# A graph layer's node stage: the squares of the result ahead of the gates on ScalarE, and x plus beta on GpSimd

## The edit

On ScalarE the squares of the result (`square_result`) move from the end of the round to the place behind tanh, ahead of the first half of the gates. On VectorE `variances` moves from behind the second `low_x` to behind the second `add_sums`. The addition of beta to x leaves VectorE, which read beta from PSUM; GpSimd does it at the end of its round, with beta from SBUF. The copy of beta to PSUM goes.

```diff
-        rows_ps = psum("rows_ps", [P, 2, D])
+        rows_ps = psum("rows_ps", [P, 1, D])
-        gamma_ps, beta_ps = rows_ps[:, 0], rows_ps[:, 1]
+        gamma_ps = rows_ps[:, 0]
@@ GpSimd
+            def add_beta(t):
+                if not t.below(2):
+                    pool.wait_ge(resid_set, t.n - 1)
+                pool.tensor_tensor(x_beta[:, t.slot], x_in[:, t.slot4],
+                                   beta_b[:].unsqueeze(1).to_broadcast([P, ROWS, D]), ALU.add).then_inc(x_beta_set, 1)
...
                 if peeled is None or peeled >= 2:
                     root(t)
+                if live(peeled, 1):
+                    add_beta(t.at(-1))
@@ ScalarE
             act.copy(gamma_ps, gamma_b[:]).then_inc(rows_kept, 1)
-            act.copy(beta_ps, beta_b[:]).then_inc(rows_kept, 1)
...
                 if live(peeled, 1):
                     tanh(t.at(-1))
+                if peeled == 2:
+                    act.wait_ge(spread_clear, 1)
+                if peeled is None or peeled >= 3:
+                    act.wait_ge(var_set, t.n - 2)
+                if live(peeled, 3):
+                    square_result(t.at(-3))
                 if live(peeled, 0):
                     gates(t, 0)
                 if live(peeled, -1):
                     high_x(t.at(1), 0)
-                if peeled == 2:
-                    act.wait_ge(spread_clear, 1)
-                if peeled is None or peeled >= 3:
-                    act.wait_ge(var_set, t.n - 2)
                 if live(peeled, 2):
                     square_state(t.at(-2))
                 if live(peeled, 0):
...
                 if live(peeled, 3):
-                    square_result(t.at(-3))
                     normalise(t.at(-3))
@@ VectorE
-            dve.wait_ge(rows_kept, 2)
+            dve.wait_ge(rows_kept, 1)
...
-            def add_beta(t):
-                dve.tensor_tensor(x_beta[:, t.slot], x_in[:, t.slot4],
-                                  beta_ps.unsqueeze(1).to_broadcast([P, ROWS, D]), ALU.add).then_inc(x_beta_set, 1)
...
                 if live(peeled, 0):
                     add_sums(t, 1)
-                if live(peeled, 1):
-                    add_beta(t.at(-1))
+                if peeled is None or peeled >= 2:
+                    variances(t, peeled)
                 if live(peeled, 0):
                     reset(t, 1)
                 if live(peeled, -1):
                     low_x(t.at(1), 1)
-                if peeled is None or peeled >= 2:
-                    variances(t, peeled)
                 if live(peeled, 1):
                     update(t.at(-1))
```

## The program it belongs to

```python
h = jnp.concatenate([x[row], x[col]], axis=-1)
msgs = silu(h @ W1.T + b1) @ W2.T + b2
agg = segment_sum(msgs, row, n_nodes) / (cnt + 1e-08)
gi = agg @ w_ih.T + b_ih
gh = x @ w_hh.T + b_hh
r = sigmoid(i_r + h_r)
z = sigmoid(i_z + h_z)
n = tanh(i_n + r * h_n)
x_new = (1.0 - z) * n + z * x
mu, var = mean(x_new), var(x_new)
y = gamma * (x_new - mu) / sqrt(var + 1e-05) + beta
out = layernorm(x + y)          # over the 256 features, eps 1e-05
```

## Where the time went without the edit

| | |
|---|---|
| median of 3 runs | 2729.7 us (2728.7 to 2730.14) |
| profiled execution, its own time | 2727.07 us |
| its span | 2725.3 us |
| node stage | from about 1.3 ms to the end |
| four rounds of it, from the start of a shift (L1258) at 2000.63 to that at 2055.26 | 54.63 us |
| busy over the whole span: PE, DVE, ACT, POOL | 82%, 74%, 52%, 52% |
| DVE, one x plus beta (L1216) | 1208 ns |
| DVE, reset product (L1208), low part of x (L1194), half a block each | 687 ns, 680 ns |
| ACT, gates of half a block (L1086) | 1060 ns |
| ACT, square of one row in four (L1091) | 499 ns |
| POOL, difference (L1050), product (L1054), root (L1058) | 2373, 2389, 1743 ns |

### One profiled run, no edit

How to read it: one execution, slowest core, us unless ns; L and a number is a source line. 1 busy time by engine, 2 the same in 40 slices (tenths; PEclk the granted TensorE clock), 3 DMA queues, 4 the chain that set the end, 5 groups by cost and what they waited for, 6 DMA issues and landing times.

```text
span 2725.3 us, 48214 instructions
## 1 busy us (share of the span) xinstructions
PE 2222.1 (82%) x13972; PEld 1910.9 (70%) x13972; DVE 2028.8 (74%) x5181; ACT 1414.7 (52%) x3399; POOL 1406.2 (52%) x950
## 2 busy tenths in 40 slices
PE   4567689999999999986487888878887878788873
PEld 2244478999899998976476776667676667666763
DVE  5977755566566656653288888888888888888896
ACT  1144433333333333331157777777777777777776
POOL 1022245777777777775234444444444444444444
PEclk9999989999999999997799888988898989898886
DMA  8999997777777777776645555555555555555552
GB/s 330 393 393 395 395 392 195 139 141 143 137 138 144 141 136 140 143 132 112 125 170 193 193 191 191 192 192 192 192 192 192 192 192 192 192 192 192 192 193 72
DMA packets 144901, 542.93 MB, mean 199 GB/s; under 512 B 16612, under 2 KB 18918, under 8 KB 132366
## 3 DMA queue, kind: packets, MB, share of 16 engines
q1 hardware_dynamic: 97826, 414.04, 40.1%
q0 software_dynamic: 47040, 128.49, 25.3%
HBM read 259.66 MB, written 282.80 MB: 199 GB/s over the span
## 4 chain that ended last, share of the span: by engine, by line
DVE 27%; issue 12%; ACT 10%; PE 1%; DVEq 1%; ACTq 0%; POOL 0%; DMA 0%; POOLq 0%
ACT squares L1091 7%; DVE resid L1243 6%; DVE rz L1204 5%; DVE new L1222 5%; DVE resid L1234 5%; DVE nxt_lo L1194 2%; ACT nxt_hi L1078 2%; DVE cand L1213 1%; DVE cand L1208 1%; DVE var_eps L1254 1%; DVE less L1227 1%; DVE shift L1258 1%; PE nrz_ps L1163 0%; PE h_ps L1164 0%; DVEq L1202 0%
## 5 line engine op out<-in xcount | busy, mean ns | idle before, releaser
L404 POOL DMA_INDIRECT xe<-in_x_dram,gidx x392 | 393.4, 1004 | 168.4 <-issue 144.6
L1050 POOL TENSOR_TENSOR new<-x_in,cand 128x1024 f32<-128x1024 f32 x98 | 232.6, 2373 | 429.4 <-ACT cand L1082 429.4
L416 POOL DMA_INDIRECT sums<-total,sidx x196 | 313.5, 1600 | 152.5 <-DMA sums<-total,sidx 58.1
L1147 PE MATMUL turn_ps<-ident,x_in 128*128 128x128 f32 x784 | 150.4, 324 | 274.7 <-DVE nxt_lo L1194 246.8
L1108 ACT ACTIVATE result<-resid,shift,rstd 128x256 f32<-128x256 f32 x392 | 203.9, 591 | 304.8 <-DVE shift L1258 304.8
L518 ACT ACTIVATE sig<-hid_ps 128x512 f32<-128x512 f32 x98 | 58.6, 598 | 548.3 <-PE hid_ps L680 548.3
L1163 PE MATMUL nrz_ps<-hh_hi,nxt_hi 128*128 128x512 f32 x784 | 332.1, 424 | 0.0
L1163 PE MATMUL nrz_ps<-hh_hi,nxt_lo 128*128 128x512 f32 x784 | 328.4, 419 | 0.0
L1163 PE MATMUL nrz_ps<-hh_lo,nxt_hi 128*128 128x512 f32 x784 | 326.2, 416 | 0.0
L1058 POOL TENSOR_TENSOR rstd<-var_eps,minus_half 128x8 f32<-128x8 f32 x99 | 172.5, 1742 | 291.0 <-DVE var_eps L1254 290.9
L1147 PEld LDWEIGHTS turn_ps<-ident,x_in 128*128 128x128 f32 x784 | 105.5, 164 | 309.3 <-DVE nxt_lo L1194 276.9
(11 more groups left out here) (177 smaller groups left out, 7071.6 us busy)
## 6 DMA issues: line engine op xcount, KB each, us to landing
sums<-fill SPq DMA_DIRECT2D x131, 1152.0 KB, 5.8
g_in<-sums SPq DMA_DIRECT2D x97, 1536.0 KB, 7.5
x_in<-in_x_dram SPq DMA_DIRECT2D x97, 512.0 KB, 3.6
out_dram<-result SPq DMA_DIRECT2D x97, 512.0 KB, 3.0
xe<-in_x_dram,gidx POOLq DMA_INDIRECT x392, 3.7
sums<-total,sidx POOLq DMA_INDIRECT x196, 6.0
g_in<-sums SPq DMA_DIRECT2D x1, 1008.0 KB
xe<-in_L_gnn_w_hh_dram SPq DMA_DIRECT2D x1, 768.0 KB, 5.7
```

The source lines that it names most:

```text
L404: pool.indirect_dma_start(out=xe[:, t.slot4, j, :], out_offset=None, in_=x[:, :], in_offset=bass.IndirectOffsetOnAxis(ap=gidx[:, t.slot4, ...
L416: pool.indirect_dma_start(out=sums[:, :], in_=total[:, t.total_slot, tile, :], in_offset=None, out_offset=bass.IndirectOffsetOnAxis(ap=sid ...
L1050: pool.tensor_tensor(new[:, t.slot], x_in[:, t.slot4], cand[:, t.slot], ALU.subtract).then_inc(diff_set, 1)
L1147: ins = pe.transpose(turn_ps[:, k, jj * P:(jj + 1) * P], x_in[:, t.slot4, 2 * h + jj, k * P:(k + 1) * P], ident[:])
```

## Measured

New time over old: 1.0658, so slower.

| | before | after |
|---|---|---|
| median, us | 2729.92 (2728.7 to 2731.05, 4 runs) | 2909.37 (2907.23 to 2911.19, 4 runs) |
| ratio to before, 95% interval | | 1.0658 (1.0646 to 1.0671) |
| span of the profiled execution, us | 2725.3 | 2905.5 |
| one round, mean of 72 rounds before and 63 after, us | 13.65 | 15.53 |

The change made the kernel 6.6% slower. The round is taken from the starts of the shift, the instruction in which a round of VectorE turns from one norm to the other: 73 of them from 1659.2 to 2642.3 us before, 64 from 1663.5 to 2641.7 us after. So a round grew by 1.87 us, and over 97 rounds that makes 182 us, against the 180 us by which the span grew. The loss lies in the rounds of the node stage.

What follows compares the result with a forecast made beforehand. The node stage's round was taken to be bound by a loop through ScalarE, its terms summing to 13.70 us, up to 13.83, against 13.66: 4 to 16 us more over some 94 rounds. Forecast 2737 us, range 2722 to 2751.

Steps and rivals of the forecast that it cites:

- a longer loop through ScalarE: Node-stage round: squares, 2.0 us, between tanh and first gates lengthen ScalarE's loop, 0.04 to 0.17 us a round; slower, chance 0.45.
- where it idles, after the root: End of GpSimd's round: it takes on beta's addition, about 2.4 us, in idle time; a round holds only 6.5 us of its work.
- the sum for the round: Node stage: the chain from the start of one shift to the next through ScalarE, 13.70 us against 13.66 before.
- the last, 2.71 us for update, mean and back to the shift: End of VectorE's round, behind the second gates' product and subtraction: update, mean and return to shift take 2.71 us.
- The terms before it: From the shift through normalising, tanh, squares, both gates and VectorE's products to the update: forecast at 10.99 us.
- the gates would come 1.5 us after VectorE is free for them: First gates on ScalarE end at 6.24 us from the shift; VectorE, free at about 4.7, waits 1.5 us.
- the 2.4 us that it was spared: VectorE's round loses the addition of beta, 1.21 us, and the 1.23 us wait for squares: together 2.4 us.
- The upper bound of that sum: Round of up to 13.83 us instead of 13.70, if VectorE starts late after ScalarE's signals.
- The strongest case against the forecast: Not slower: short handovers and no stall at the loop's turn, 13.54 us a round, about 2719 us; faster 0.21, same 0.34.
- VectorE's stall at the loop's turn: VectorE, every fourth round of the node stage: a stall of 0.46 us that could disappear in the new waits for gates.

## Looking back

### Why the prediction was wrong

The change moved the squares of the result ahead of the gates on ScalarE, and moved x plus beta from VectorE (beta in PSUM) to the end of GpSimd's round (beta in SBUF). The forecast was 2737 us, 0.3% slower; measured were 2909.37, 6.6% slower (ratio 1.0658, 1.0646 to 1.0671).

That "slower" had the largest chance, 0.45, is no merit: it stood for a longer loop through ScalarE, worth 4 to 16 us, and the loss came from something else.

**Main cause: GpSimd's addition of beta stops VectorE's update, 1.8 us a round, in 96 of the 98 blocks.** The update adds the candidate to the state, one row in each of four instructions. The first of the four takes 2.21 us instead of 0.41. It starts while GpSimd's addition of 2.36 us runs and ends when that has ended; its two inputs both lie in SBUF. With one of the inputs taken from PSUM instead (the row of gamma, the candidate left out), the addition running beside it as before, all four updates took 0.41 us and the kernel 2758 us; the 34 us left above the kernel before are about what a small VectorE instruction behind the updates, with its input in SBUF, now stood still, 0.36 us a round. With the same addition moved to the start of GpSimd's round, beside VectorE's instructions that read an operand from PSUM, the kernel took 2724.5 us, the same as before the change (1.0004, 0.9994 to 1.0014). The update lies on the loop that sets the round, so the whole stall counts: the round of 15.53 us, less 1.8, is 13.73, next to the 13.70 that was forecast, and 98 x 1.8 = 176 of the 180 us by which the span grew are accounted for.

**The step that failed: GpSimd takes on the addition, about 2.4 us, "where it idles, after the root", with nothing put down for the VectorE instructions beside it.** The cost on GpSimd was sized rightly (2383 ns), and GpSimd did have the time. But an idle engine was taken for a free one. In the sum for the round the term that missed is the last, 2.71 us for update, mean and back to the shift: it measured 4.51 us (2016.19 to 2020.70), the 1.80 us of the stall more. The terms before it, from the shift to VectorE's first product behind the gates and on to the update, were forecast at 10.99 us and measured 10.99 in the same round. What the addition reads was not compared with what VectorE does in that stretch. The trace of before could have raised the question, though not settled it: GpSimd's two long instructions there, 2.37 and 2.39 us in the mean, ran, but for the first and last rounds, only beside VectorE instructions with an operand in PSUM (the sums, the scaling by gamma, the reset product, the low part of x, x plus beta):

```profile
2003.92 2.37 POOL L1050 TENSOR_TENSOR new<-x_in,cand 128x1024 f32<-128x1024 f32 x1 [4.10 <-ACT cand L1082]
2006.37 2.40 POOL L1054 TENSOR_TENSOR new<-new,rz 128x1024 f32<-128x1024 f32 x1
```

```profile
2003.76 1.64 DVE L1234 SCALAR_TENSOR_TENSOR resid<-new,less,rows_ps 128x256 f32<-128x256 f32 x4
2005.32 0.68 DVE L1208 TENSOR_TENSOR cand<-h_ps,rz 128x512 f32<-128x512 f32 x1
2005.92 0.68 DVE L1194 TENSOR_TENSOR nxt_lo<-turn_ps,nxt_hi 128x512 fp32r<-128x512 f32 x1
...
2007.65 1.21 DVE L1216 TENSOR_TENSOR x_beta<-x_in,rows_ps 128x1024 f32<-128x1024 f32 x1
```

Beta was in PSUM for VectorE, and the change put the sum on GpSimd at the one place where VectorE's list reads SBUF alone: update, mean, shift and residual.

The Trainium skill states the rule on its page "SBUF — State Buffer", section "Who interferes with whom": a VectorE instruction with two SBUF inputs contends with a GpSimd instruction that reads SBUF, and who comes second is blocked until the first is done. The traces agree for the long additions, in both directions: the update, behind GpSimd's addition, takes 2.21 us instead of 0.41; and where VectorE's addition of the mean (1.22 us, both inputs in SBUF) came first, GpSimd's addition showed 3.15 us instead of 2.38.

**What held: the loop through ScalarE.** It was forecast that the gates would come 1.5 us after VectorE is free for them, since the squares now precede them; after the change VectorE waits 1.47 us for the first gates and 0.92 for the second in the round shown, and 2.2 us a round in the mean (212.7 us in all), about the 2.4 us that it was spared. The sum for the round, 13.70 us, is within 0.01 of the 13.69 us that the kernel showed with the addition at the start of GpSimd's round. The upper bound of that sum, 13.83 us, allowed 0.13 us for late starts, for which the forecast showed no row; in the round after, VectorE starts 0.03 to 0.04 us behind the gates.

**The strongest case against the forecast, 13.54 us a round and 2719 us, did not come.** It needed VectorE's stall at the loop's turn, 0.46 us in every fourth round, to vanish in the new waits. With the addition at the start of GpSimd's round the stall did stop counting: none of 73 rounds there took over 13.73 us, where every fourth took 14.01 before. But the loop through ScalarE kept each of them at 13.62 us or more. The rival that was missing, a VectorE instruction stopped by GpSimd, is the one that happened.

**ScalarE's new order alone is a small loss.** With the addition of beta left on VectorE, the new order and the earlier variances took 2740.1 us, 1.0067 of before (1.0046 to 1.0088). The addition of beta on GpSimd alone, with the old order, took 2938 us: there it stopped the shift for 2.2 us a round.

### What to carry to other kernels

Before work goes from VectorE to an idle GpSimd, list what VectorE runs in that stretch and where its inputs lie: here the same addition cost some 180 us beside instructions that read only SBUF, and nothing beside ones with an operand in PSUM. A stall of this kind stands in no column of idle time; it shows as one instruction of a group that is longer than its twins and ends with GpSimd's, so compare means and extremes of a group with the trace before. And when a wait is taken away, add up the next-longest loop: here 2.4 us a round that VectorE was spared came back as waits for the gates.

### What the runs showed of the hardware that was not expected

- A very small instruction stands still like a large one. With the addition of beta on GpSimd and the old order, the shift, 128x4 with both inputs in SBUF, took 2.35 us instead of 0.15, until GpSimd's addition had ended.
- Two inputs are not needed: `TENSOR_SCALAR` with one input and its output in SBUF, float32, stands still too. One of 128x4, behind updates that read PSUM, took 0.51 us beside GpSimd's addition, and the variances, 128x8, took 0.56 beside GpSimd's product, instead of 0.17; both ended 0.03 us behind GpSimd's instruction. The Trainium skill, on "SBUF — State Buffer", section "Who interferes with whom", counts `tensor_scalar` among the operations that can take both ports by a performance mode, if their operands meet its conditions; the stalls agree with it, but no run here shows in which mode they ran.
- GpSimd's power of 128x8, the root, does not lengthen VectorE's instructions beside it. In the trace of before it runs from 2011.63 to 2013.37 us beside the updates, which read only SBUF and take 0.42 us each; the longest of all 392 is 424 ns. The Trainium skill, on "SBUF — State Buffer", section "Terms", has the ports that the two engines share locked for the full instruction; for this small one, by the span that the profile reports, VectorE was not held up so long. The first update starts 0.17 us before the power, and the power takes 1.74 us there against 1.65 in the kernel after, beside instructions with an operand in PSUM; so it may be GpSimd that waits, for some 0.1 us. Whether the power's span is longer than its reading, or what else lets VectorE through, was not tried.

```profile
2011.63 1.74 POOL L1058 TENSOR_TENSOR rstd<-var_eps,minus_half 128x8 f32<-128x8 f32 x1 [2.87 <-DVE var_eps L1254]
```
